# Reordered transposes, split banks and a per-expert sum in a four-layer attention and expert kernel

## The diff under test

In the first attention, VectorE now copies the first half of the transposed queries (between its two products with the reciprocal sums) and ScalarE the second; the order of TensorE's work in a turn is changed; and the transposes of the first group start when all but the last tile of queries are normalised. In the first expert layer the router and some matmuls on the context go ahead of the hidden layer, the hidden layer goes token half by token half, and VectorE adds each expert's output to one of two running sums (even experts into `x`, odd ones into `part`) while GpSimd joins the two; the layernorm's statistics are taken tile by tile within that loop. In the second attention, the first maxima go through four banks, with a dummy matmul behind each tile. The diff, with renamed semaphores and the plain changes of a bank number left out:

```diff
...
         hh0 = work[:, 2048:4096].bitcast(F16).rearrange("p (c v n) -> p c v n", c=2, v=2)
-        yw = work[:, 4096:6144].rearrange("p (z e d) -> p z e d", z=2, e=E0)
+        part = work[:, 4096:4096 + 2 * D].rearrange("p (z d) -> p z d", z=2)
...
                 if j == 0:
+                    pe.wait_ge(s_qed, g + 1)
+                if j == 2:
                     pe.wait_ge(s_qea, g + 1)
-                if j == 2:
-                    pe.wait_ge(s_qed, g + 1)
                 for half in range(2):
...
                 if g and half:
-                    pe.wait_ge(s_qea, g + 1)
+                    pe.wait_ge(s_qed, g + 1)
                 elif g:
-                    pe.wait_ge(s_qed, g)
+                    pe.wait_ge(s_qea, g)
                 o = ps[:, q_bank(g, half), :].bitcast(F16)
...
                 if it == 0:
+                    pe.wait_ge(s_qn, 2 * T)
                     pe.wait_ge(s_mt, 1)
...
                     summed(it - 1)
+                    times_values(it - 1, 0)
                 if now:
                     scores(it, 3)
-                if behind:
-                    times_values(it - 1, 0)
-                if now:
-                    scores(it, 4)
                 if it + 2 < GT:
...
                     times_values(it - 1, 1)
+                if now:
+                    scores(it, 4)
                 if it + 2 < GT:
+                    scores_for_max(it + 2, 0)
                     queries_in(it + 2, 1)
-                    scores_for_max(it + 2, 0)
                 if it in (GT - 2, GT - 1):
...
             eng.wait_ge(s_qt, 2 * g + half + 1)
-            if half == 0:
+            if half == 1:
                 eng.activation(dst, o, ACT.Copy).then_inc(s_qea, 1)
...
         def attention_act(act):
-            act.wait_ge(s_kl, GT)
             for it in groups():
+                if it == 0:
+                    act.wait_ge(s_kl, GT)
                 for n in range(SL):
...
                 if it + 2 < GT:
-                    queries_out(act, it + 2, 0)
+                    queries_out(act, it + 2, 1)
...
                 for half in range(2):
+                    if half and g + 3 < GT:
+                        queries_out(dve, g + 3, 0)
                     dve.wait_ge(s_pv, 3 * g + half + 2)
...
                 if it + 2 < GT:
-                    queries_out(dve, it + 2, 1)
+                    if it < 1:
+                        queries_out(dve, it + 2, 0)
                     maxima(it + 2, (0,))
...
             return 5 if g == 1 else 4
+        def max_bank(n, u):
+            return u if n in (0, 2, 4, 6) else 6 + u
+        def max_bank_read(n, u):
+            return 2 * (n - (2 if n < 2 * TB else 1)) + u + 1
...
                 for u in range(2):
-                    if g or t:
-                        pe.wait_ge(s_mxb, 2 * (TB * g + t - 1) + u + 1)
+                    if g or t >= 2:
+                        pe.wait_ge(s_mxb, max_bank_read(TB * g + t, u))
                     lo, hi = 2 * R1 * u, 2 * R1 * u + 2 * R1
-                    pe.matmul(ps[:, 6 + u, 0:2 * M], qT1[lo:hi, g, t * P:t * P + P], kb[lo:hi, g, 2 * u:2 * u + 2, 0:M],
+                    pe.matmul(ps[:, max_bank(TB * g + t, u), 0:2 * M], qT1[lo:hi, g, t * P:t * P + P], kb[lo:hi, g, 2 * u:2 * u + 2, 0:M],
                               start=True, stop=True, tile_position=(lo, 0)).then_inc(s_s1b, 1)
...
                 pe.wait_ge(s_mdb[g % 2], 64 * (g // 2 + 1))
+                if g == 0:
+                    pe.wait_ge(s_mxb, 2 * 6 + 2)
                 for j in range(G):
...
                     scores_for_max(g, t)
+                    busy(pe, 2, 1)
             for it in range(GT + 1):
...
                         dve.tensor_reduce(mx1[:, g % 2, t, 2 * u:2 * u + 2],
-                                          ps[:, 6 + u, 0:2 * M].rearrange("p (j m) -> p j m", j=2),
+                                          ps[:, max_bank(TB * g + t, u), 0:2 * M].rearrange("p (j m) -> p j m", j=2),
                                           AX.X, ALU.max, negate=True).then_inc(s_mxb, 1)
...
-        def gates_dve(dve, k, link, meanwhile=None):
+        def gates_dve(dve, k, link, beside_max=None, beside_index=None):
...
             dve.tensor_tensor(gt[:, LG], lp, wide(g1[:, 0, :]), ALU.subtract).then_inc(s_gm, 1)
-            if meanwhile:
-                meanwhile()
             dve.wait_ge(s_ge, k + 1)
...
                 last = dve.max(g8[:, 0, t, :], gt[:, GA, t, :])
+            if beside_max:
+                beside_max()
             link(last)
...
                 last = dve.max_index(gi[:, t, :], g8[:, 0, t, :], gt[:, GA, t, :])
+            if beside_index:
+                beside_index()
             link(last)
...
-            def hidden_lo(c):
-                dve.wait_ge(s_h0, c + 1)
-                dve.tensor_tensor(hh0[:, c, 1, :], hs[:, c, :], hh0[:, c, 0, :], ALU.subtract).then_inc(s_l0, 1)
-            hidden_lo(0)
-            gates_dve(dve, 0, link, lambda: hidden_lo(1))
+            def hidden_lo(u):
+                for c in range(2):
+                    dve.wait_ge(s_h0, 2 * u + c + 1)
+                    dve.tensor_tensor(hh0[:, c, 1, u * N:u * N + N], hs[:, c, u * N:u * N + N],
+                                      hh0[:, c, 0, u * N:u * N + N], ALU.subtract).then_inc(s_l0, 1)
+            gates_dve(dve, 0, link, lambda: hidden_lo(0), lambda: hidden_lo(1))
             dve.wait_ge(s_cum, 1)
-            cum = ps[:, 4, 0:T * 8].rearrange("p (t e) -> p t e", t=T)
+            cum = ps[:, 5, 0:T * 8].rearrange("p (t e) -> p t e", t=T)
             link(dve.scalar_tensor_tensor(out=gt[:, KM], in0=cum, scalar=float(CAP), in1=gt[:, MA],
...
             link(dve.tensor_tensor(gt[:, CO], gt[:, KM], wide(g1[:, 1, :]), ALU.mult))
+            def after(count):
+                dve.wait_ge(s_dve, count)
+            measured = {}
             for t in range(T):
-                dve.wait_ge(s_y0, t + 1)
-                if t >= 2 and t - 2 not in DVE_TILES:
-                    dve.wait_ge(s_x0, x0_count(t - 2))
-                dve.tensor_tensor(yw[:, t % 2], ps[:, 2 * (t % 2):2 * (t % 2) + 2, :].rearrange("p a (e d) -> p (a e) d", d=D),
-                                  bc(gt[:, CO, t, :], [P, E0, D], 2), ALU.mult).then_inc(s_yw, 1)
-                if t in DVE_TILES:
-                    dve.wait_ge(s_yw, t + 1)
-                    link(dve.tensor_reduce(obo[:, 1, :], yw[:, t % 2].rearrange("p e d -> p d e"), AX.X, ALU.add))
-                    link(dve.tensor_tensor(x[:, t, :], x[:, t, :], obo[:, 1, :], ALU.add))
+                for u in range(2):
+                    dve.wait_ge(s_y0, 2 * t + u + 1)
+                    y = ps[:, 2 * (t % 2) + u, :].rearrange("p (e d) -> p e d", d=D)
+                    weight = [gt[:, CO, t, 4 * u + e:4 * u + e + 1] for e in range(4)]
+                    if u:
+                        after(even)
+                    even = counted(dve.scalar_tensor_tensor(out=x[:, t, :], in0=y[:, 0], scalar=weight[0], in1=x[:, t, :],
+                                                            op0=ALU.mult, op1=ALU.add))
+                    if u:
+                        dve.wait_ge(s_yw, 2 * t + 1)
+                        odd = counted(dve.scalar_tensor_tensor(out=part[:, t % 2], in0=y[:, 1], scalar=weight[1],
+                                                               in1=part[:, t % 2], op0=ALU.mult, op1=ALU.add))
+                    else:
+                        if t >= 2:
+                            dve.wait_ge(s_x0, t - 1)
+                        odd = counted(dve.tensor_scalar(part[:, t % 2], y[:, 1], weight[1], None, ALU.mult))
+                    after(even)
+                    even = counted(dve.scalar_tensor_tensor(out=x[:, t, :], in0=y[:, 2], scalar=weight[2], in1=x[:, t, :],
+                                                            op0=ALU.mult, op1=ALU.add))
+                    after(odd)
+                    dve.scalar_tensor_tensor(out=part[:, t % 2], in0=y[:, 3], scalar=weight[3], in1=part[:, t % 2],
+                                             op0=ALU.mult, op1=ALU.add).then_inc(s_yw, 1)
+                if t >= 1:
+                    dve.wait_ge(s_x0, t)
+                    measured[t - 1] = counted(dve.bn_stats(st[:, t - 1, :], x[:, t - 1, :]))
+                if t >= 2:
+                    after(measured[t - 2])
+                    dve.bn_aggr(mv[:, t - 2, :], st[:, t - 2, :])
...
-            statistics_of(range(T), True)
+            after(even)
+            dve.wait_ge(s_yw, 2 * T)
+            link(dve.tensor_tensor(x[:, T - 1, :], x[:, T - 1, :], part[:, (T - 1) % 2], ALU.add))
+            measured[T - 1] = counted(dve.bn_stats(st[:, T - 1, :], x[:, T - 1, :]))
+            after(measured[T - 1])
+            for t in (T - 2, T - 1):
+                last = dve.bn_aggr(mv[:, t, :], st[:, t, :])
+            last.then_inc(s_mv, 1)
             layernorm(2)
...
```

(103 more changed lines are left out.)

## What the kernel has to compute

```python
x = x + tanh(g_xattn[0]) * xattn0(layernorm(x), ctx)   # 16 heads of 64, 154 keys, q and k normalised per head, softmax
x = x + tanh(g_ffn[0])   * ffn0(layernorm(x))          # 8 experts, top 2 of a softmax, capacity 160, hidden 256, silu
x = x + tanh(g_xattn[1]) * xattn1(ctx, ctx, layernorm(x))  # 16 heads of 8, exp features, softmax, 154 keys
x = x + tanh(g_ffn[1])   * ffn1(layernorm(x))          # 8 experts, top 1, hidden 512, gelu

def ffn0(x):                       # every expert is computed for every token, then weighted
    gates = softmax(x @ w_router.T)
    combine = ...                  # the two largest, those over the capacity dropped, renormalised
    hidden = silu(x @ w_gate.T)
    return sum(combine[:, e:e + 1] * (hidden @ w_down[e].T) for e in range(8))
```

## Where the time went without the edit

| | us |
|---|---|
| median of 3 runs (lowest to highest) | 396.68 (396.54 to 396.99) |
| the profiled execution's own time | 395.36 |
| span of its profile | 393.5 |
| TensorE (PE) busy | 325.2 (83%) |
| VectorE (DVE) busy | 246.2 (63%) |
| ScalarE (ACT) busy | 182.8 (46%) |
| GpSimd (POOL) busy | 171.4 (44%) |
| chain that ended last: PE, DVE, POOL, ACT | 54%, 15%, 12%, 8% |

### One profiled run, no edit

The page is one execution under the profiler, slowest core; times in us unless marked ns, Lnnn a source line. Parts: engine busy times, 40 slices in busy tenths (PEclk is TensorE's granted clock), DMA queues, the critical chain, the costliest instruction groups (busy, mean ns, idle before and its releaser), DMA issues.

```text
span 393.5 us, 5951 instructions
## 1 busy us (share of the span) xinstructions
PE 325.2 (83%) x2027; PEld 161.8 (41%) x2027; DVE 246.2 (63%) x634; ACT 182.8 (46%) x358; POOL 171.4 (44%) x191
## 2 busy tenths in 40 slices
PE   1988997658899999999889968999999986057992
PEld 0333433334333333567445433333335344015881
DVE  5896875954677777252568883346667576503773
ACT  2355863835666666410718312054445602006991
POOL 4713762954655855599004421012224220520465
PEclk9998996758999999999969978599999999559999
DMA  8910000400000000003000000002312100144010
GB/s 246 275 29 0 2 1 1 173 0 2 2 2 2 2 1 2 2 1 109 0 2 0 0 2 1 1 1 60 104 56 56 54 2 0 54 129 127 23 33 4
DMA packets 13742, 15.35 MB, mean 39 GB/s; under 512 B 2944, under 2 KB 10123, under 8 KB 13584
## 3 DMA queue, kind: packets, MB, share of 16 engines
q1 hardware_dynamic: 12848, 13.38, 11.8%
q0 software_dynamic: 864, 1.58, 1.2%
HBM read 13.28 MB, written 4.01 MB: 44 GB/s over the span
## 4 chain that ended last, share of the span: by engine, by line
PE 54%; DVE 15%; POOL 12%; ACT 8%; issue 8%; DMA 2%; POOLq 0%; ACTq 0%; DVEq 0%
PE ps L614 7%; PE ps L1560 6%; POOL el L542 6%; PE ps L451 4%; PE ps L1446 4%; PE ps L1460 2%; PE ps L623 2%; PE ps L602 2%; PE ps L351 2%; PE ps L1631 2%; PE ps L1617 2%; PE ps L648 2%; PE ps L632 2%; PE ps L643 2%; PE ps L653 2%
## 5 line engine op out<-in xcount | busy, mean ns | idle before, releaser
L542 POOL TENSOR_TENSOR el<-e,eh 128x512 f16<-128x512 f32 x40 | 45.8, 1160 | 37.0 <-ACT eh L532 36.9
L728 DVE TENSOR_REDUCE qT<-ps 128x2 f32<-128x308 f32 x64 | 27.5, 471 | 30.3 <-PE ps L614 30.3
L1274 POOL TENSOR_TENSOR big<-stage,big 128x512 f16<-128x512 f32 x16 | 18.6, 1182 | 61.1 <-ACT big L1408 61.1
L529 ACT ACTIVATE e<-ps 128x512 f32<-128x512 f32 x40 | 24.0, 601 | 32.1 <-PE ps L396 25.7
L351 PE MATMUL ps<-ident 128*128 128x512 f16 x76 | 23.8, 448 | 17.9 <-issue 13.4
L614 PE MATMUL ps<-kT,big 64*128 64x308 f32 x128 | 32.5, 516 | 2.6 <-DVE qT L728 2.6
L554 DVE TENSOR_REDUCE mx<-ps 128x2 f16<-128x308 f32 x64 | 27.8, 479 | 4.3 <-PE ps L382 3.2
L1290 POOL DMA_INDIRECT out<-work,ids_i x15 | 16.8, 1118 | 26.5 <-DVE work L1160 19.6
L614 PEld LDWEIGHTS ps<-kT,big 64*128 64x128 f32 x128 | 14.7, 204 | 27.3 <-DVE qT L728 20.0
L1560 PE MATMUL ps<-big,work 128*128 128x512 f16 x96 | 23.8, 411 | 1.8 <-DVE work L1056 1.8
L1446 PE MATMUL ps<-stage,ctxT 128*128 128x512 f32 x48 | 24.4, 651 | 1.0 <-DVE work L1025 0.7
(11 more groups left out here) (254 smaller groups left out, 717.4 us busy)
## 6 DMA issues: line engine op xcount, KB each, us to landing
stage<-w_in SPq DMA_DIRECT2D x16, 256.0 KB, 2.9
sorted_tokens<-unused_in SPq DMA_DIRECT2D x1, 1927.5 KB, 13.6
stage<-wdown_in SPq DMA_DIRECT2D x1, 1024.0 KB, 4.8
work<-sorted_tokens SPq DMA_DIRECT2D x3, 258.0 KB, 4.8
work<-sorted_tokens SPq DMA_DIRECT2D x3, 256.0 KB, 4.0
stage<-wk_in SPq DMA_DIRECT2D x1, 512.0 KB, 3.8
pay<-x_in SPq DMA_DIRECT2D x1, 512.0 KB, 7.3
stage<-wv_in SPq DMA_DIRECT2D x1, 512.0 KB, 8.1
```

Source lines behind the costliest of these rows:

```text
L529: act.activation(e32[:, slot, :], ps[:, s_bank(i), :], ACT.Exp).then_inc(s_e, 1)
L542: pool.tensor_tensor(el[:, g % 2, slot, :], e32[:, slot, :], eh[:, g % 2, slot, :], ALU.subtract).then_inc(s_el, 1)
L728: dve.tensor_reduce(mx1[:, g % 2, t, 2 * u:2 * u + 2], ps[:, 6 + u, 0:2 * M].rearrange("p (j m) -> p j m", j=2), AX.X, ALU.max, negate=Tru ...
```

## Expected

The prediction took the kernel as successive stages, each with its own limit, so gains add: 2.3 (attention start) + 3 (turns) + 3 (expert weights) + 3.7 (second attention's maxima) = 12 us, giving 384.7 us, range 379.5 to 390.0 us.

## Timing with the edit

New time over old: 0.9534, so faster.

The changed kernel took 377.71 us (median of 4 runs, 376.82 to 380.79) against 396.75 us for the kernel before (396.54 to 396.99): a ratio of 0.9534, with a 95% interval of 0.9475 to 0.9592. That is 19.0 us, where I had forecast 12.0 us and put the lower end of the range at 379.5 us. The profiled execution took 378.6 us with a span of 376.8 us, 16.7 us under the span before. The traced execution before (395.36 us) lies under its median and the one after over its own, so 2.3 us of the 19.0 us lie in no stretch of the two traces. So where the question is a few microseconds, lengths of stretches in the traces stand beside the totals.

What follows compares the result with a forecast made beforehand.

Steps and rivals of the forecast that it cites:

- the expert sum: First expert layer: 64 adds at 0.345 us, 25.5 us with statistics and other work, so the sum hardly changes.
- the first maxima of the second attention: Second attention: four banks instead of two shorten the first maxima from 13.2 us to about 9.5 us, gaining 3.7 us.
- the start of the first attention: First attention: starting without the last query tile and copying on VectorE brings the first maxima forward by about 2.3 us.
- That VectorE would set the pace: Second attention's first maxima: with four banks VectorE is the limit, at about 9.5 us.
- the second half of that term: First attention's start: copying on VectorE instead of waiting 1.17 us for ScalarE's copy, part of the 2.3 us.
- The turns of the first attention: First attention, steady turns: moving the late copy into VectorE's gap gains 0.5 us per turn, 3 us over six.
- The weights of the experts: First expert layer: with the router ahead of the hidden layer, the weights are ready about 3 us earlier.
- The strongest way to the other side: Expert layer: each of 64 adds waits 0.25 us for the one before, 16 us more, giving 400.7 us; slower 0.04.

## Looking back

### Why the prediction was wrong

The direction was right and the size was not: 12.0 us forecast, 19.0 us measured, outside the range. The main cause of the measured outcome, its largest single part and the largest part of the miss, is the new form of the expert sum (two running sums, joined on GpSimd, with the statistics within the loop), which I had counted as worth nothing. Put alone into the kernel before it gave 5.4 us (ratio 0.9848, 0.9797 to 0.9898), and with the old sum put back into the changed kernel 5.0 us returned in the stage and the stretch behind it. The other large parts are the first maxima of the second attention (4.5 us between the traces) and the start of the first attention (3.4 us). That the total missed by 7 us and no more is in part luck: between the two traces the terms that came out larger than forecast add up to 9.7 us, and two that came out smaller took 5.0 us of that back.

1. The expert sum, the step that failed. I took 64 adds at 0.345 us, 22 us, and found no gain. 0.345 us is how long one such add lasts in the trace, not how far apart two may start. With two running sums in turn the adds start every 0.26 us, 16.6 us for 64, and the stage fell from 25.4 to 20.4 us; 1.9 us of that fall stayed when the old sum was put back, and belong to tiles that were ready earlier. With a single running sum, where each add waits for the one before it, the distance was 0.39 us and the kernel took 385.76 us instead of 377.71. So the duration was right for neither case: too long for independent adds and too short for dependent ones. The row that I took it from, weighted adds near the end of the kernel before, gave lengths alone; in the same trace those adds and the ones behind them start 0.38 us later where they wait for their neighbour and 0.27 us where they don't, which I did not look up. The Trainium skill, in "Perfetto Trace Analysis", section "Optimizing Scalar/DVE Operations", gives about 125 ns of fixed time per VectorE instruction on PSUM and says that the profile shows about twice that, because the half spent on the write's acknowledgement overlaps with the next instruction. With 128 columns at 1.05 ns (this case's products: 1.22 us for 1024 columns, 0.68 us for 512) an estimate by that page of the Trainium skill is 0.26 us from start to start, and the trace agrees with 0.26. With the fixed time taken twice, the estimate by that page of the Trainium skill for the length in a row is about 0.38 us, where the rows show 0.34.

2. The clock behind the sum, which I had not counted. Before, the statistics of all eight tiles stood behind the sum; TensorE waited 2.53 us for the variances and worked at 0.50 from about 232 to 238 us, through the transposes and feature maps. In the changed kernel the statistics are within the sum, the longest idle time of TensorE there is 0.85 us, and the stretch runs at 1.00: 6.61 us instead of 7.95. With the old sum put back the wait of 2.53 us and the low clock (0.60, 8.54 us) came back with it. Over all eight traces it is the same: where TensorE was idle here for 2.53 us (twice) or 4.25 us (one running sum, statistics within the loop all the same) the clock fell to 0.50 behind it, and in the five where the longest idle time was 0.85 us at most it stayed at 1.00. So the low clock came with the long idle time, and the place of the statistics is one part of what shortens it; moving them alone was not tried. Another 1.26 us came in the pipeline of the second attention, which no longer starts at the low clock; that belongs to the next point, for with the new sum alone in the kernel before the pipeline still took 50.61 us.

3. The first maxima of the second attention: 3.7 us forecast and 4.5 us measured. That two banks make the engines alternate was right. The share of the banks alone, with the clock held at 1.00 by the dummy matmuls, is 2.54 us (11.16 us with two banks, 8.62 with four). The rest is the clock, for which I had no term of its own: with two banks and no dummies TensorE works in fits and the clock falls (0.71 before); with two banks and dummies it was at 1.00, and with four banks at 1.00 with or without dummies. That VectorE would set the pace did not come true with the dummies: TensorE is busy for 8.40 of the 8.62 us, VectorE for 6.75.

4. The start of the first attention, about right: 2.3 us forecast, 3.4 us up to the first scores between the two profiles, where TensorE no longer waits for the last tile of queries (the first transposes start at 76.72 us instead of 79.74). Over all traces it is less: in the five kernels with the new start the transposes begin between 75.97 and 80.13 us, 77.8 on average, and in the three with the old one between 79.65 and 79.74. The copy on VectorE, the second half of that term, won nothing by itself: TensorE waited 1.15 us for it instead of 1.17 for ScalarE's. The matmuls behind it came 0.9 us sooner after the first transposes because eight transposes stand ahead of them instead of sixteen (1.01 us instead of 1.89).

5. The turns of the first attention, the second step that failed: 3 us forecast, 0.15 us measured over all turns. The wait for the late copy did go: before, VectorE's copy stood ahead of the maxima at the start of a turn, and TensorE waited for the first of those,

```profile
119.67 0.69 DVE L511 COPY qT<-ps 128x1024 f16<-128x1024 f16 x1
...
120.28 3.60 DVE L554 TENSOR_REDUCE mx<-ps 128x2 f16<-128x308 f32 x8
...
120.81 0.69 PE L382 MATMUL ps<-kT,qT 128*128 128x154 f16 x4 [0.48 <-DVE mx L554]
```

   and after, ScalarE's copy of the second half stands ahead of most exponentials of the new turn, and the third scores wait for those:

```profile
117.73 1.03 ACT L509 ACTIVATE qT<-ps 128x1024 f16<-128x1024 f16 x1
...
118.63 0.62 ACT L530 ACTIVATE e<-ps 128x512 f32<-128x512 f32 x1
...
119.79 0.61 PE L396 MATMUL ps<-qT,kT 128*128 128x512 f16 x2 [0.52 <-ACT eh L533]
```

   The wait has moved from one copy to the other, and this turn fell from 9.89 to 9.60 us (the low parts on GpSimd start at 116.30 and 126.19 us before, at 115.43 and 125.03 us after). Over the later turns the gain is nearer to the forecast: from the first low part of the third group to that of the eighth, five turns, it was 51.58 us before and 49.39 us after, and it was within 0.01 us of one or the other in the six further kernels, according to the attention they have. That is 2.2 us, 0.44 us per turn against the 0.5 that I put. What failed is the first turns: from the first scores to the third group's low parts it was 21.05 us instead of 19.02. Work that starts earlier runs into the transfer of the maxima, TensorE stood idle for 2.47 us, where the longest idle time there was 1.82 us before, and in this execution the clock then fell:

```profile
97.37 0.61 PE L396 MATMUL ps<-qT,kT 128*128 128x512 f16 x2 [2.47 <-DMA qT<-mx0T]
```
```profile
95.00:97.00 2.00, 0.00 (x0) 0.00 (x0) 0.30 (x1) 0.96 (x1) 1.64 (x2) 1.00 0.03 5
97.00:99.00 2.00, 1.52 (x10) 0.71 (x10) 0.85 (x2) 0.98 (x3) 0.00 (x0) 0.94 0.00 0
99.00:101.00 2.00, 2.00 (x14) 1.05 (x16) 1.22 (x4) 1.68 (x5) 1.82 (x2) 0.50 0.00 0
101.00:103.00 2.00, 2.00 (x22) 0.36 (x14) 1.24 (x4) 0.49 (x2) 1.59 (x2) 0.70 0.00 0
```

   In the kernel with one running sum, whose attention is the same, the clock did not fall at this place, and the attention's turns took 89.64 us instead of 90.87. With the whole first attention of before put back, the kernel took 382.22 us, 4.5 us more than the changed kernel, where 5.3 us were forecast for start and turns together; the attention ended 5.6 us later there, and a part of that was won back behind it.

6. The weights of the experts, the third step that failed: 3 us earlier forecast, 0.84 us measured (0.3 to 0.8 us in the four other kernels with the new expert layer and attention). The gates' exponential did move ahead, by 5.5 us against the residual that stands ahead of this layer, but the change also puts the low parts of the hidden layer ahead of the search for the indices, and VectorE waits there for ScalarE:

```profile
193.29 0.69 DVE L1067 TENSOR_TENSOR work<-work 128x512 f16<-128x512 f32 x1 [2.28 <-ACT work L1414]
...
194.57 0.69 DVE L1067 TENSOR_TENSOR work<-work 128x512 f16<-128x512 f32 x1 [0.59 <-ACT work L1414]
```

   The mask of the chosen experts was ready 18.5 us behind that residual, against 18.7 us before. The hidden layer's matmuls also ran at a clock of 0.50 here for most of their time, 4.67 us for twelve instead of 2.76; before, the low clock fell on the first twelve matmuls of the expert outputs (5.30 us, after 2.75). One run says more: with the first attention of before in front of the same new expert layer the clock was at 0.50 for 3.4 us of this stage instead of 6.8, the mask was ready 16.9 us behind the residual, and the weights came 2.8 us earlier behind the residual than in the kernel before, close to the 3 us. About 0.5 us of the difference was VectorE's part of the layernorm, which was quicker there; how the rest divides between the wait and the clock stays open.

The strongest way to the other side, 64 adds that each wait for the one before, was a real price: with one running sum it was 0.13 us per add, half of the 0.25 us that I had put, and 8 us in all. The change avoids it with its second sum.

### What to carry to other kernels

Cost a row of small VectorE instructions by the distance from start to start in a run of like ones, and ask of each whether it waits for the one before: two sums in turn made 64 adds 7 us cheaper than one. What an engine does last in a stage is worth more than its own length where TensorE waits for it: shortening TensorE's idle time there from 2.5 to 0.9 us kept the clock up for the stretch behind. When a copy is moved from one engine to another, follow what then stands behind it in that engine's order; the wait may only change its name.

### What the runs showed of the hardware

An add of 128 x 128 from PSUM lasts 0.34 to 0.35 us on VectorE; two that don't depend on each other start 0.26 us apart, and where the second waits for the first 0.39 us apart. The Trainium skill, in "VectorE: DVE Perf Modes", section "The DRAIN you can't avoid", says that the next operation, if it is held, doesn't start until the pipe is empty. By the same section of the Trainium skill a semaphore after each operation costs nothing extra, as measured there on copies. Here all adds signal a semaphore, and independent ones still start before the one ahead has ended; those that waited for their neighbour's started 0.13 us later each, so the wait was not free here.

The granted clock after much the same idle time was not the same in each execution. In the five kernels with the new first attention TensorE stands idle once near 95 to 101 us, on the same instructions in the same order. After 2.25, 2.47 (the changed kernel) and 2.53 us the clock fell to 0.50, and after 2.37 (one running sum) and 2.39 us it stayed at 1.00. In the projections from 30 to 45 us, which no kernel here changes, the mean clock lay between 0.66 and 1.00, and the first transposes behind them began between 75.97 and 80.13 us in these five kernels, which are the same up to there.
